# A recommender with a graph: setup, node copies and end reordered, one more gathered category in each layer

**Profile.** How to read it: one execution, slowest core, us unless ns; L and a number is a source line. 1 busy time by engine, 2 the same in 40 slices (tenths; PEclk the granted TensorE clock), 3 DMA queues, 4 the chain that set the end, 5 groups by cost and what they waited for, 6 DMA issues and landing times.

```text
span 3552.8 us, 67238 instructions
## 1 busy us (share of the span) xinstructions
PE 3330.2 (94%) x16112; PEld 1658.6 (47%) x16112; DVE 3160.5 (89%) x7156; ACT 2622.2 (74%) x5519; POOL 2734.1 (77%) x2034
## 2 busy tenths in 40 slices
PE   1788889998988999999999999999999999999998
PEld 0354444444544544444444444444444444444444
DVE  5978899988777699999999999999999999999997
ACT  3444457776977888787878787878777778787876
POOL 1668878874866778888888888888888888888886
PEclk9989999999999999999999999999999999999999
DMA  7434422222222222222122222122222122222221
GB/s 178 115 95 114 116 62 54 49 61 64 36 46 53 35 73 47 60 48 62 47 62 52 62 46 62 46 61 47 61 47 62 46 61 47 61 47 61 47 61 22
DMA packets 110110, 220.16 MB, mean 62 GB/s; under 512 B 76691, under 2 KB 82784, under 8 KB 93989
## 3 DMA queue, kind: packets, MB, share of 16 engines
q1 hardware_dynamic: 42375, 197.60, 16.9%
q0 software_dynamic: 66832, 17.65, 8.3%
q10 hardware_dynamic: 782, 3.50, 0.5%
HBM read 203.46 MB, written 13.04 MB: 61 GB/s over the span
## 4 chain that ended last, share of the span: by engine, by line
PE 85%; DVE 7%; issue 3%; ACT 2%; DMA 2%; POOL 1%; DVEq 0%; SPq 0%; ACTq 0%; POOLq 0%
PE bank L885 67%; PE bank L865 6%; PE bank L859 6%; PE bank L814 3%; PE bank L850 2%; DVE wide L1596 2%; PE bank L829 1%; POOL gath L592 1%; DMA wide<-in_cate 1%; DVE top L1320 1%; ACT oh_lo L1024 1%; PE bank L817 1%; DVE X L1544 1%; DVE keys L1323 1%; DVE oh_lo L1345 0%
## 5 line engine op out<-in xcount | busy, mean ns | idle before, releaser
L885 PE MATMUL bank<-wide,T 125*128 125x500 f16 x11780 | 2697.3, 376 | 67.7 <-DVE wide L1596 55.7
L1596 DVE TENSOR_SCALAR wide<-wide 125x1000 f16<-125x1000 f16 x5316 | 2310.4, 477 | 214.8 <-PE bank L885 201.9
L885 PEld LDWEIGHTS bank<-wide,T 125*128 125x128 f16 x11780 | 1122.9, 99 | 1467.1 <-issue 158.2
L592 POOL DMA_INDIRECT gs<-out_d,slot_src x946 | 1320.5, 1396 | 283.0 <-issue 273.5
L1044 ACT ACTIVATE wide<-dist,one 125x1000 f16<-125x1000 f16 x574 | 644.9, 1124 | 69.3 <-PE bank L885 42.9
L1035 ACT ACTIVATE dist<-wide 125x1000 f16<-125x1000 f16 x574 | 588.6, 1025 | 10.5 <-DVE wide L1540 7.6
L592 POOL DMA_INDIRECT wide<-T_d,slot_cate x240 | 323.6, 1349 | 117.4 <-issue 93.7
L981 ACT ACTIVATE wide<-bank,sc_i 64x500 f32<-64x500 f32 x250 | 165.8, 670 | 312.7 <-PE bank L885 312.7
L1000 ACT ACTIVATE wide<-wide,b,g 128x500 f32<-128x500 f32 x250 | 200.6, 802 | 168.9 <-DVE wide L1553 167.3
L592 POOL DMA_INDIRECT sqj<-dis_d,listmem x160 | 244.0, 1525 | 65.2 <-issue 59.1
L865 PEld LDWEIGHTS bank<-wm,wide 128*125 128x125 f32 x2000 | 261.1, 192 | 36.8 <-ACT wide L1000 2.9
(11 more groups left out here) (232 smaller groups left out, 2222.1 us busy)
## 6 DMA issues: line engine op xcount, KB each, us to landing
wide<-cate_d SPq DMA_DIRECT2D x125, 1220.7 KB
nodemem<-in_node SPq DMA_DIRECT2D x50, 312.5 KB, 3.2
gs<-out_d,slot_src POOLq DMA_INDIRECT x946
wide<-cxp_d SPq DMA_DIRECT2D x750, 15.6 KB
cxp_d<-wide SPq DMA_DIRECT2D x6, 875.0 KB
wide<-T_d,slot_cate POOLq DMA_INDIRECT x240, 4.0
wide<-in_cont SPq DMA_DIRECT2D x1, 3500.0 KB
u_d<-nodemem POOLq DMA_DIRECT2D x3, 875.0 KB, 4.5
```

The costliest lines, as they stand in the source:

```text
L592: G.indirect_dma_start(out=out, out_offset=None, in_=table, in_offset=bass.IndirectOffsetOnAxis(index, 0)).then_inc(done, 16)
L885: ins = mm(psA[q][b][:, 0:BLK], lhsT=T16[:, j, c, :], rhs=onehot[kt % RING][:, b * BLK:(b + 1) * BLK], start=kt == 0, stop=kt == count - 1 ...
L1596: made = V.tensor_scalar(onehot[kt % RING], cate_b[q][:, c, :], float(P * jj), None, ALU.is_equal)
```

**Timings so far.**

| what | value |
|---|---|
| time, median of 3 runs (lowest to highest) | 3557.42 us (3551.82 to 3573.47) |
| profiled execution: time, span | 3554.95 us, 3552.8 us |
| PE (TensorE products) busy | 3330.2 us, 94% |
| DVE (VectorE) busy | 3160.5 us, 89% |
| ACT (ScalarE) busy | 2622.2 us, 74% |
| POOL (GpSimd) busy | 2734.1 us, 77% |
| chain that ended last, by engine | PE 85%, DVE 7%, issue 3%, ACT 2%, DMA 2%, POOL 1% |

**Reference program.**

```python
deg = segment_sum(ones(E), dst, N)
dis = where(deg > 0, rsqrt(maximum(deg, 1.0)), 0.0)
norm = dis[src] * dis[dst]
x = node_emb; out = x * alpha
for _ in range(3):
    x = segment_sum(x[src] * norm[:, None], dst, N)
    out = out + x * alpha
ce = cate_table[cf] * (cf != 0)[..., None]
cate_emb = layer_norm(ce.reshape(E, 5 * 64) @ Wc + bc, ln1_g, ln1_b)
cxn = (cx - mu) * rsqrt(var + EPS) * bn_g + bn_b
cont_emb = layer_norm(cxn @ Wq + bq, ln2_g, ln2_b)
seq = layer_norm(relu(concat([cate_emb, cont_emb])) @ Wm + bm, ln3_g, ln3_b)
y = concat([out[src], out[dst], seq]) @ Wf + bf
```

**Patch.** In setup the loads of categories and edge ends are issued after the continuous features have landed; GpSimd reduces the table's maximum ahead of its copy of the categories; VectorE makes the 16-bit table, and prepares the last weights, ahead of the features' means. The copy of the projected nodes moves from step 47 of its superblock to step 4 of the next one. In the first superblock of every layer three instead of two categories are gathered. At the end the norm and the sum of the first 992 columns are done between the steps of the last superblock, and those of its 8 columns after it.

```diff
+MOST = E // P - SB // P
...
-        plan += [(1, [dict(cats=(0, 1), graph=(n, 0))]), (1, [dict(graph=(n, 1))])]
+        plan += [(1, [dict(cats=(0, 1, 2), graph=(n, 0))]), (1, [dict(graph=(n, 1))])]
...
-AT_NODES_COPY = 47
+AT_NODES_COPY = 4
...
+            pool.wait_ge(s_tmax, 1)
+            G.partition_all_reduce(tmax[:, 1:2], tmax[:, 0:1], 128, RMAX).then_inc(s_tall, 1)
             pool.wait_ge(s_cate, 32)
             G.tensor_copy(cate_h, cate_i).then_inc(s_cateh, 1)
-            pool.wait_ge(s_tmax, 1)
-            G.partition_all_reduce(tmax[:, 1:2], tmax[:, 0:1], 128, RMAX).then_inc(s_tall, 1)
...
-            act.wait_ge(s_tabT, 16)
+            act.wait_ge(s_w4, 1)
+            for k in range(2):
+                for c in range(2):
+                    act.dma_start(w4[D * k:D * k + D, 2 * k + c:2 * k + c + 1],
+                                  Wf[c * D:(c + 1) * D].rearrange("(d o) -> d o", o=1)).then_inc(s_w4, 16)
+            act.wait_ge(s_cont, 32)
             for a, b in HEADS:
                 act.dma_start(cate_i[a:b, :], cate[a:b, :]).then_inc(s_cate, 16)
...
-            act.wait_ge(s_cont, 32)
             for f in range(CONT):
...
-            for step in (lambda b: lo_copy(i, q, b), lambda b: square(i, q, b), lambda b: rstd(i, b), lambda b: relu(i, b),
-                         lambda b: last_square(i, b)):
+            for b in range(NB):
+                lo_copy(i, q, b)
+            act.wait_ge(t_zq, (NSB - 1) * NB + PRIME)
+            A(var3[:, 0:MOST], var3[:, 0:MOST], ACT.Ln, scale=1.0 / D, bias=eps[0:P, :]).then_inc(s_fs, 1)
+            for b in range(NB):
+                square(i, q, b)
+            act.wait_ge(s_fs, 1)
+            A(var3[:, 0:MOST], var3[:, 0:MOST], ACT.Exp, scale=-0.5).then_inc(s_fs, 1)
+            for step in (lambda b: rstd(i, b), lambda b: relu(i, b), lambda b: last_square(i, b)):
                 for b in range(NB):
                     step(b)
-            act.wait_ge(s_fin, 1)
-            A(var3[:, :], var3[:, :], ACT.Ln, scale=1.0 / D, bias=eps[0:P, :]).then_inc(s_fs, 1)
-            act.wait_ge(s_fs, 1)
-            A(var3[:, :], var3[:, :], ACT.Exp, scale=-0.5).then_inc(s_fs, 1)
+            act.wait_ge(t_zq, NSB * NB + PRIME)
+            A(var3[:, MOST:COLS], var3[:, MOST:COLS], ACT.Ln, scale=1.0 / D, bias=eps[0:P, :]).then_inc(s_fs, 1)
+            act.wait_ge(s_fs, 3)
+            A(var3[:, MOST:COLS], var3[:, MOST:COLS], ACT.Exp, scale=-0.5).then_inc(s_fs, 1)
...
-                    if project is not None and v == AT_NODES_COPY:
-                        copy_nodes(project, graph[1])
+                    if graph and graph[0] == 0 and graph[1] and v == AT_NODES_COPY:
+                        copy_nodes(graph[1] - 1, graph[1] - 1)
...
-            dve.wait_ge(s_fs, 2)
-            link(V.tensor_tensor(num3[:, :], num3[:, :], var3[:, :], ALU.mult))
-            link(V.tensor_tensor(num3[:, :], num3[:, :], yd, ALU.add))
+            for b in range(NB):
+                normalise(i, q, b)
+
+            def sums(a, b, done):
+
+                dve.wait_ge(s_fs, done)
+                link(V.tensor_tensor(num3[:, a:b], num3[:, a:b], var3[:, a:b], ALU.mult))
+                return V.tensor_tensor(num3[:, a:b], num3[:, a:b], yd[:, a:b], ALU.add)
+
+            link(sums(0, MOST, 2))
+            for b in range(NB):
+                last_bias(i, b)
...
-            V.tensor_tensor(ys, ys, num3[:, :], ALU.add).then_inc(s_y, 1)
+            V.tensor_tensor(ys[:, 0:MOST], ys[:, 0:MOST], num3[:, 0:MOST], ALU.add)
+            link(sums(MOST, COLS, 4))
+            V.tensor_tensor(ys[:, MOST:COLS], ys[:, MOST:COLS], num3[:, MOST:COLS], ALU.add).then_inc(s_y, 1)
```

More of the change, by code:

```diff
@@ L402, in rec_kernel @@
         t_Z, t_zb, t_zq = sem("t_Z_done"), sem("t_zb_ready"), sem("t_z_taken")
-        s_fin, s_fs, s_y, s_out = sem("fin_var"), sem("fin_rstd"), sem("y_ready"), sem("y_stored")
+        s_fs, s_y, s_out = sem("fin_rstd"), sem("y_ready"), sem("y_stored")
         primed = [*t_rowsfree, *s_nfree, s_xev, t_x, t_V, t_ln, t_sd, t_xn, t_Z, t_zb, t_zq, t_Cfree, t_R, s_ext]
@@ L950, in _ @@
             act.wait_ge(s_cont, 32)
+            for a, b in HEADS:
+                act.dma_start(cate_i[a:b, :], cate[a:b, :]).then_inc(s_cate, 16)
+            for k, x in enumerate((src_e, dst_e)):
+                for a, b in HEADS:
+                    act.dma_start(ends[a:b, k, :], x[a:b, :]).then_inc(s_ends, 16)
             for f in range(CONT):
@@ L1185, in _ @@
             dve.sem_inc(s_ready, 1)
[L1188 to L1194, removed]
-            dve.sem_inc(s_bs, 1)
-            dve.wait_ge(s_bt, 1)
-            V.tensor_scalar(bstat[:, 0, :], psS[0:P, 0:CONT], 1.0 / E, None, ALU.mult)
-            link(V.tensor_scalar(bstat[:, 2, :], psS[0:P, 0:CONT], -1.0 / E, None, ALU.mult))
-            dve.sem_inc(s_bmean, 1)
             dve.wait_ge(s_tall, 1)
@@ L1209, in _ @@
             dve.sem_inc(s_t16, 1)
+            dve.wait_ge(s_par, 16 * NPAR)
+            centre(bqr[:, :], 1, D)
+            centre(wq6[:, :], XROWS, D)
+            dve.sem_inc(s_bqp, 1)
+            centre(wm[:, 0:D], 128, D)
+            link(V.tensor_tensor(gw[:, :], v3[:, 0, :], v3[:, 2, :], ALU.mult))
+            link(V.tensor_tensor(wtmp[:, :], wm[:, 0:D], gw[:, :], ALU.mult))
+            link(V.tensor_reduce(wm[:, D:D + 1], wtmp[:, :], AX.X, ALU.add))
+            link(V.tensor_copy(brow[:, 0:D], v3[0:P, 3, :]))
+            centre(brow[:, 0:D], P, D)
+            link(V.tensor_tensor(wtmp[0:P, :], brow[:, 0:D], gw[0:P, :], ALU.mult))
+            link(V.tensor_reduce(brow[:, D:D + 1], wtmp[0:P, :], AX.X, ALU.add))
+            link(V.tensor_tensor(wtmp[0:P, :], v3[0:P, 1, :], v3[0:P, 2, :], ALU.mult))
+            link(V.tensor_reduce(k0[:, 0:1], wtmp[0:P, :], AX.X, ALU.add))
+            link(V.tensor_tensor(k0[:, 1:2], k0[:, 0:1], bfb[:, :], ALU.add))
+            dve.wait_ge(s_sqs, CONT)
+            dve.sem_inc(s_bs, 1)
+            dve.wait_ge(s_bt, 1)
+            V.tensor_scalar(bstat[:, 0, :], psS[0:P, 0:CONT], 1.0 / E, None, ALU.mult)
+            link(V.tensor_scalar(bstat[:, 2, :], psS[0:P, 0:CONT], -1.0 / E, None, ALU.mult))
+            dve.sem_inc(s_bmean, 1)
             dve.wait_ge(s_cateh, 1)
@@ L1265, in _ @@
             V.tensor_copy(bqc[D:2 * D, :], psB[D:2 * D, 0:1])
[L1268 to L1280, removed]
             dve.wait_ge(s_call, 1)
@@ L1665, in _ @@
             i, q = NSB - 1, (NSB - 1) % 2
[L1666 to L1671, removed]
+            for b in range(NB):
+                add_parts(i, q, b)
             dve.wait_ge(s_ydl, 16)
             link(V.tensor_scalar(yd, yd, k0[:, 1:2], None, ALU.add))
-            dve.wait_ge(s_fs, 2)
-            link(V.tensor_tensor(num3[:, :], num3[:, :], var3[:, :], ALU.mult))
-            link(V.tensor_tensor(num3[:, :], num3[:, :], yd, ALU.add))
+            for b in range(NB):
[5 more added lines that the diff above has]
+            link(sums(0, MOST, 2))
+            for b in range(NB):
+                last_bias(i, b)
             for h in range(2):
```

**Estimate beforehand.** Matrix products bound the kernel over most of the span, but the change acts elsewhere. Terms: -12 - 2 - 15 - 3 + 20 = -12 us, giving 3545 us, 8 in 10 between 3522 and 3564.

**Outcome.** The kernel needs nearly the same time, 0.43% less.

| | before | after |
|---|---|---|
| time, median of 18 runs (lowest to highest) | 3562.01 us (3549.54 to 3573.47) | 3546.01 us (3538.35 to 3555.88) |
| ratio after/before, 95% interval | | 0.9957 (0.9946 to 0.9968) |
| profiled execution's span | 3552.8 us | 3544.7 us |
| PE, DVE, ACT, POOL busy | 94, 89, 74, 77% | 94, 89, 74, 78% |
| chain that ended last: PE, DVE, POOL | 85, 7, 1% | 79, 7, 7% |

What follows compares the result with a forecast made beforehand.

Steps and rivals of the forecast that it cites:

- Setup, 14 us forecast: Before the first superblock: maximum and 16-bit table ahead, 12 us off though categories land 3 us later; weight work 2 more.
- Degree pass, 15 us forecast: Ten node copies wait 26.9 us for the projection; copying later gives 15 us, as GpSimd's gathers nearly fill the pass.
- Layers, 20 us lost forecast: 20 us added: 8 more gathers ahead of the next table's maximum cost 9 us at each border, 3 before layer 1.
- TensorE's saving turns into waiting: In each layer's first superblock, 20 products of about 0.21 us, less 0.4 us, are saved but become waiting.
- End, 3 us forecast: Behind the last product, five successive steps over 1000 columns; most columns now go earlier, 3 us off.
- The way to a slower kernel: Gathers already set the degree pass's pace, copies give nothing, and all three layers lose the full 12 us: 3576 us.

**Why the prediction was right.**

The forecast was 3545 us, and 3546.01 us were measured; the way there was the one that was forecast, term by term in the large terms, with some luck in the small ones. In short: the change's gains in setup (13.5 us) and in the degree pass (11 to 18 us by the profile) reach the end of the kernel, and the third gathered category in the layers, which takes products from TensorE, costs 19 us by the trace, because GpSimd issues eight more row gathers ahead of the step that everything in the next layer waits for. With two categories put back in the layers, and the rest of the change kept, the kernel took 3529.72 us, 31 us less than the 3560.37 us of before beside it; with three categories alone it took 3580.84 us, 20 us more (17 to 34 us by the interval of the ratio).

- **Setup, 14 us forecast (12 for the categories and the table, 2 for the small weight work).** Right in sum, and in part by luck: the first superblock starts at 89.74 us instead of 103.22 (89.7 to 90.2 in three profiles with this setup, 102.8 to 103.2 in three with the old one; no run took the setup alone). The step that waited for the categories and the table comes 14.8 us earlier, not 12. But the 2 us for the weight work did not reach the total: its 3.7 us are gone from the path, and a new wait of 3.75 us for ScalarE, with 1.3 us more in the first four subtractions (3.95 instead of 2.69 us), took their place. The load that starts later cost less than the forecast 3 us: the categories land 0.5 us later, though their load begins 22 us later, when the features have landed.
- **Degree pass, 15 us forecast from 26.9 us of waits.** Right in size. With the copies moved alone the pass and its close took 13.7 us less in the trace and the kernel 0.5% less (interval 0.3 to 0.7%); the whole change shortened the same stretch by 18.3 us, and by 10.7 us in two other kernels with the same setup and pass. Profiles of this stretch differ by 5 to 8 us without any cause in the code, so these do not contradict each other. That not all of the 26.9 us came was forecast from GpSimd's nearly full time. The trace with the copies alone bears it out, with row gathers on 54% of its chain there. The kernel after the whole change does not: no gather is among the large groups of its chain. TensorE's idle time fell there by 25 us, but the same products took 6.8 us longer at a granted clock of 0.88 beside 0.92. The forecast had no term for that, and why the clock was lower is not shown.
- **Layers, 20 us lost forecast: 3 ahead of layer 1 and 9 at each of two borders.** Right in sum and place (the terms as forecast add up to 21): between the first superblocks of layers 1 and 2 the time grew by 11.1 us (122.2 to 133.3), between those of layers 2 and 3 by 7.7 us (129.2 to 136.9), and behind the last border by 0.5 us, where no further table is needed. The border of layer 1 is the 3 and a 9 together. What settles the mechanism is the run in which TensorE had its three categories but GpSimd fetched one tile of eight: 3528.92 us, the 19 us gone. The Trainium skill, page "DMA: Bandwidth & Descriptors", section "SWDGE vs HWDGE vs iDMA", says that the descriptors of DMAs issued from GpSimd are computed there in software; the trace agrees in that a gather of 125 rows mostly holds GpSimd for 1.2 us, with another 0.3 us to the next, but does not show what GpSimd does in that time.
- **TensorE's saving turns into waiting.** Right in that nothing of it reaches the time; where it goes was only half foreseen. Sixty long products fewer are about 11 us of work after taking off the small ones. In the run that left out most of the added gathers and kept that saving, the layers took 379.2 us beside 380.1 with two categories. In layers 2 and 3 the graph products wait for the gathers behind the table's store, and a shorter superblock only arrives earlier at that wait: ScalarE, which prepares these products, waited 14.8 us for gathered rows instead of 6.1. But TensorE itself was not idle for longer (33.7 us beside 33.2). Its remaining products took longer, at a granted clock of 0.94 beside 0.97. The forecast had no term for the clock, and how the saving divides between the two is not shown.
- **End, 3 us forecast.** In the two profiles compared only 1.2 us came: from ScalarE's first instruction behind the last one-hot product to the last sum, 18.6 us became 17.4. The five long steps are gone: what is left of them takes 1.1 us instead of 6.0. But the logarithm of the first 992 columns (1.11 us) stands ahead of the squares, and the variance products behind them took 1.98 and 2.01 us instead of 1.11 and 1.08, at a granted clock of 0.52 and then 0.50 (1.2 GHz) where the kernel before still had 1.00 (2.4 GHz). The forecast took no such cost into the sum. The slower clock is not the reordering alone: with the node copies alone, and the old end, one of the two variance products took 2.00 us as well. The new end with two categories had its clock fall at the same product, and there the stretch took 16.8 us beside 20.4, 3.6 us less. So the forecast size holds where the clock is alike.

The way to a slower kernel that was named, gathers that already bound the degree pass so that the copies give nothing, did not come: they hold most of its chain only where the copies were moved alone.

**What to carry to other kernels.**

Before giving an engine more work because another one is busier, look at what the first must do next and who waits for it: here 12 us of gathers ahead of one reduction, with 3.3 us of idle time to take them, cost 8 to 9 us at a border, and the 11 us of products saved gave the layers nothing clear of the noise (379.2 us beside 380.1), because other waits and a lower clock took them up. A change of several parts is best read by the starts of its stages in both traces: a total of 15 us was over 30 gained and 16 to 19 lost again, and the change without its third category is the faster kernel. When a wait on the path is removed, count less than the whole of it: with the copies moved alone a nearly full GpSimd came next, and in the whole change 25 us less of idle time of TensorE gave 18, because its products took longer at a lower clock. A sum that comes out right can still hide terms that cancel, as the weight work and ScalarE's new wait did here.

**What the runs showed of the hardware.**

The granted clock of TensorE fell at different points of the tail from run to run: of the two variance products after the last one-hot product, none took 2 us in the kernel before and with three categories alone, one in the runs with two categories and with the copies alone, both after the change and with one tile fetched. TensorE had been idle 2.0 us ahead of the first of them with the old end and 2.6 us with the new one; by the last products (1.9 us for eight, in all six profiles) the clock was at 1.2 GHz everywhere.

In three kernels with the same setup and the same degree pass the profiles gave that pass granted clocks of 0.88, 0.87 and 0.86. The same 1861 products (1859 recorded in the second) were busy for 356.0, 361.4 and 363.0 us, and the pass took 399.1, 406.7 and 406.6 us.

Two loads that had run at the same time took nearly as long in all when one was started behind the other: the second, begun 22 us later, landed 0.5 us later than before, and the first was there at 28 us. The DMA engines were busy 94 and 92% of the time in the two halves of this stretch (6.5 to 28 and 28 to 41 us), against 100 and 98% before.
